# A mixture-of-experts block followed by an attended convolution: results scattered to token order instead of gathered, and no fills between the chunks of the first scatter

### Which function is being tuned?

```python
# layer 0
x = depthwise_conv7x7(input, dw_kernel) + dw_bias
x = layer_norm_over_channels(x) * ln_gamma + ln_beta      # tokens xf: (T, 128)
logits = xf @ Wg + bg                                     # 8 experts
topv, topi = top_k(logits, 2); wts = softmax(topv)
order = argsort(-wts[:, 0])                               # the sure tokens take their places first
cap = int(1.25 * T / 8)                                   # 15,680 rows for each expert
pos = place_of_the_pick_in_its_expert(order, topi); keep = pos < cap
y = gelu(rows @ W1 + b1) @ W2 + b2                        # on each expert's 15,680 rows
moe = sum over the two picks of gate * y[slot]            # gate is 0 where not kept
x = input + x_skip + layer_scale * moe
# layer 1
a_h, a_w = coordinate_attention(x)                        # means over quarters, halves and all of x
out = conv3x3(x * a_w * a_h, wc); out = batch_norm(out + bc)
return out * sigmoid(out)
```

### Which lines change?

Each row of xe carries two more numbers: the row of the output tensor yt that belongs to its token, and the expert that was its token's first choice. Empty slots carry a number out of bounds. VectorE passes the target row on with the expert's result (rows of ye have 129 numbers), adding 100,352 where the pick is a second choice. GpSimd then loads 896 result rows of each expert in turn and scatters them to yt by that number, 7 indirect transfers for a group, 18 rounds of 8 experts; the first round is in the expert stage, the other 17 in the output stage. SyncE fills yt with zeros in rounds 1 to 16 of the expert stage. The output stage loads the two picks' rows of a chunk with one plain transfer, after as many rounds as routing found the chunk to need: the highest place (spare and kept rows) that any expert has reached at the chunk's end, over 896. The fill of 128 x 3000 between the chunks of the token scatter is gone; two small GpSimd operations for each chunk number its rows. Output buffers are two instead of four.

```diff
-LULL = 3000
+ROW = C + 2
+YROW = C + 1
+NOWHERE = 1.0e9
+GROUP = 7 * 128
+FILL_ROUNDS = 16
...
+    rounds = -(-cap // GROUP)
+    first_row = E * CHK * 2 * 14 * 8
+    assert first_row * FILL_ROUNDS == 2 * tokens
+    return dict(ROUNDS=rounds, FIRST=first_row, N=n_images, T=tokens, CAP=cap, PR=pairs, J=pairs * KT, TM=tm, TILES=tiles, DROP=E * cap)
...
-        self.chunk = [sb(f"chunk{i}", [128, CHK * C]) for i in range(self.RING)]
+        self.tokens = s["T"]
+        self.chunk = [sb(f"chunk{i}", [128, CHK, ROW]) for i in range(self.RING)]
+        self.ids = sb("ids", [128, KT])
+        self.first_expert = sb("first_expert", [128, s["J"]], BF16)
+        self.numbered = sem("numbered")
...
+    def number(self, pool, n):
 
         g, ch = divmod(n, NCHK)
         i = n % self.RING
-        pool.dma_start(self.chunk[i][:], self.xn[g * 128:(g + 1) * 128, ch * CHK * C:(ch + 1) * CHK * C]
-                       ).then_inc(self.chunk_in[i], 16)
+        pool.tensor_scalar(self.chunk[i][:, :, C], self.ids[:, ch * CHK:(ch + 1) * CHK], float(g * 128 * KT), None, ALU.add)
+        pool.tensor_scalar(self.chunk[i][:, :, C + 1], self.first_expert[:, n * CHK:(n + 1) * CHK], 0.0, None, ALU.add
+                           ).then_inc(self.numbered, 1)
+
+    def load(self, pool, n):
+
+        g, ch = divmod(n, NCHK)
+        i = n % self.RING
+        pool.dma_start(self.chunk[i][:, :, 0:C], self.xn[g * 128:(g + 1) * 128, ch * CHK * C:(ch + 1) * CHK * C]
+                       .rearrange("p (j c) -> p j c", j=CHK)).then_inc(self.chunk_in[i], 16)
...
+        if n + 1 < self.chunks:
+            self.number(pool, n + 1)
+        pool.wait_ge(self.numbered, n + 2)
...
-                    in_=self.chunk[i][:, j * C:(j + 1) * C], in_offset=None,
+                    in_=self.chunk[i][:, j, :], in_offset=None,
...
+class Results:
+
+
+    RING = 3
...
+    def shape(self, q):
+
+        r, e = divmod(q, E)
+        left = self.cap - r * GROUP
+        return (128, CHK) if left >= GROUP else (left // BLOCKS, BLOCKS)
+
+    def load(self, pool, q):
+
+        r, e = divmod(q, E)
+        p, k = self.shape(q)
+        at = e * self.cap + r * GROUP
+        pool.dma_start(self.rows[q % self.RING][0:p, 0:k, :], self.ye[at:at + p * k, :].rearrange("(p k) c -> p k c", k=k)
+                       ).then_inc(self.rows_here[q % self.RING], 16)
+
+    def turn_index(self, pool, q):
+
+        p, k = self.shape(q)
+        pool.wait_ge(self.rows_here[q % self.RING], 16 * (q // self.RING + 1))
+        pool.tensor_copy(self.index[q % self.RING][0:p, 0:k], self.rows[q % self.RING][0:p, 0:k, C]).then_inc(self.index_here, 1)
+
+    def landed(self, pool, q):
+
+        i = q % self.RING
+        pool.wait_ge(self.result_out[i], 16 * sum(self.shape(h)[1] for h in range(i, q + 1, self.RING)))
+        if q % E == E - 1:
+            pool.sem_inc(self.rounds_out, 1)
+
+    def put(self, pool, q, limit, q_end):
+
+        p, k = self.shape(q)
+        if q >= 2:
+            self.landed(pool, q - 2)
+        pool.memset(self.rows[(q + 1) % self.RING][:], 0.0).then_inc(self.cleared, 1)
+        pool.wait_ge(self.cleared, q + 1)
+        if q + 1 < q_end:
+            self.load(pool, q + 1)
+        pool.wait_ge(self.index_here, q + 1)
+        for j in range(k):
+            pool.indirect_dma_start(
+                out=self.yt[:, :],
+                out_offset=bass.IndirectOffsetOnAxis(ap=self.index[q % self.RING][0:p, j:j + 1], axis=0),
+                in_=self.rows[q % self.RING][0:p, j, 0:C], in_offset=None,
+                bounds_check=limit, oob_is_err=False).then_inc(self.result_out[q % self.RING], 16)
+        if q + 1 < q_end:
+            self.turn_index(pool, q + 1)
...
+                mine = scatter.first_expert[:, j0:j0 + JS]
+                do(dve.tensor_copy(mine, pick[0][:, 1, j0:j0 + JS]))
+                for e in range(2, E):
+                    do(dve.scalar_tensor_tensor(mine, pick[0][:, e, j0:j0 + JS], float(e), mine, ALU.mult, ALU.add))
...
                     kept = runs["kept"][:, :, 1:GR]
                     do(dve.tensor_tensor(kept, kept, spare[:].unsqueeze(2).to_broadcast([128, E, GR - 1]), ALU.add))
+                    fold(most[:, 0:GR - 1], kept, ALU.max, first, GR - 1)
+                    do(dve.memset(rounds_needed[:], 1.0))
+                    do(dve.memset(most[:, GR - 1:GR], float(CAP)))
+                    for r in range(1, s["ROUNDS"]):
+                        do(dve.scalar_tensor_tensor(rounds_needed[:], most[:], float(r * GROUP), rounds_needed[:],
+                                                    ALU.is_gt, ALU.add))
+                    do(dve.tensor_copy(needed_out_rounds[:], rounds_needed[:]))
...
+            pool.memset(zeros[:], 0.0).then_inc(ident_set, 1)
             limit = pool.to_reg(DROP - 1)
+            last_row = pool.to_reg(results.last)
             for n in range(EARLY, PR * NCHK):
                 scatter.put(pool, n, limit)
-                if n > EARLY:
-                    pool.wait_ge(rested, n - EARLY)
-                pool.memset(lull[:], 0.0).then_inc(rested, 1)
             scatter.landed(pool, PR * NCHK - 1)
+            for e in range(E):
+                pool.wait_ge(tile_out[e], 2 * 16)
+            results.load(pool, 0)
+            results.turn_index(pool, 0)
+            pool.wait_ge(filled, 16 * E * FILL_ROUNDS)
+            for q in range(E):
+                results.put(pool, q, last_row, E)
...
-                    sp.wait_ge(turned, t - RING + 1)
+                    sp.wait_ge(out_ready, t - RING + 1)
...
+            def fill(e, q):
+
+                at = q * s["FIRST"] + e * per_turn
+                sp.dma_start(y_tok[bass.ds(at, per_turn), :].rearrange("(p a r) c -> p a (r c)", p=FP, r=4),
+                             zeros[:].unsqueeze(1).to_broadcast([FP, per_turn // (4 * FP), 4 * C])).then_inc(filled, 16)
+
+            sp.wait_ge(ident_set, 3)
+            for e in range(E):
+                turn(e, e, 0, True, False)
+            with sp.Fori(1, 1 + FILL_ROUNDS) as q:
+                for e in range(E):
+                    turn(q * E + e, e, q, False, False)
+                    fill(e, q)
+            with sp.Fori(1 + FILL_ROUNDS, TILES - 1) as q:
+                for e in range(E):
+                    turn(q * E + e, e, q, False, False)
+            for e in range(E):
+                turn((TILES - 1) * E + e, e, TILES - 1, False, True)
+            sp.wait_ge(filled, 16 * E * FILL_ROUNDS)
...
+                dve.tensor_scalar(second[0:TM, :], rows_in[e % RING][0:TM, :, C + 1], float(e), float(s["T"]),
+                                  ALU.not_equal, ALU.mult).then_inc(second_set, 1)
+                dve.wait_ge(second_set, t + 1)
+                dve.tensor_tensor(rows_out[e % RING][0:TM, :, C], rows_in[e % RING][0:TM, :, C], second[0:TM, :], ALU.add)
+                dve.tensor_copy(rows_out[e % RING][0:TM, :, 0:C], back_ps[0:TM, :, :]).then_inc(out_ready, 1)
...
-    OUTS = 4
+    OUTS = 2
...
+            def load_y(g, ch, first):
+                if not first:
+                    sp.wait_ge(z_ready, (g - 1) * NCHK + ch + 1)
+                elif ch == NCHK - 1:
+                    sp.wait_ge(const_turned, 10)
+                sp.wait_ge(results.rounds_out, sp.value_load(needed[0:1, bass.ds(g * NCHK + ch, 1)], min_val=1,
+                                                             max_val=s["ROUNDS"]))
+                sp.dma_start(y_pair[ch], yt_v[bass.ds(g, 1), :, :, ch * CC:(ch + 1) * CC].rearrange("g p c d -> (g p) c d")
+                             ).then_inc(y_in[ch], 16)
...
-            limit = pool.to_reg(s["DROP"] - 1)
-
-            def pair(g, first):
-                for ch in range(NCHK):
-                    n = g * NCHK + ch
-                    if not first:
-                        pool.wait_ge(z_ready, n - NCHK + 1)
-                    if n >= 3:
-
-                        pool.wait_ge(tp_done, n - 2)
-                    if not first or ch == NCHK - 1:
-
-                        pool.wait_ge(y_in[(ch + 1) % NCHK], (g + (ch + 1) // NCHK) * (2 * CHK * 16))
-                    if first and ch == NCHK - 1:
-                        pool.wait_ge(const_turned, 10)
-                    if first:
-
-                        pool.memset(y_ring[:, ch * 2 * CC:(ch + 1) * 2 * CC], 0.0).then_inc(cleared, 1)
-                        pool.wait_ge(cleared, ch + 1)
-                    for j in range(CHK):
-                        for c in range(2):
-                            pool.indirect_dma_start(
-                                out=y[ch][c][:, j * C:(j + 1) * C], out_offset=None, in_=ye[:, :],
-                                in_offset=bass.IndirectOffsetOnAxis(ap=slots[:, c, n * CHK + j:n * CHK + j + 1], axis=0),
-                                bounds_check=limit, oob_is_err=False).then_inc(y_in[ch], 16)
-
-            for g in range(PR):
-                pair(g, g == 0)
+            last_row = pool.to_reg(results.last)
```

(106 more changed lines are left out.)

### Where does the old version spend its time?

One profiled execution on the slowest core, in us unless ns is written; L12 is line 12 of the kernel. 1 busy time (PEld: TensorE's weight loads), 2 busy tenths in 40 slices (PEclk: granted clock), 3 DMA queues, 4 the chain that ended last, 5 costly groups with the idle time before them and its releaser, 6 DMA issues. The chain is left out here.

```text
span 6822.9 us, 66184 instructions
## 1 busy us (share of the span) xinstructions
PE 5131.1 (75%) x20680; PEld 2810.4 (41%) x20680; DVE 2394.6 (35%) x4770; ACT 1506.9 (22%) x3688; POOL 3467.3 (51%) x3393
## 2 busy tenths in 40 slices
PE   9999994107877877887778994677677767777777
PEld 4556674104444444444444552333333333333333
DVE  0022248951211211221112224344444445454443
ACT  2233354502222222222222331001000001110011
POOL 0000000077777777777776005665566666566561
PEclk9999997558988988889888996788888888888888
DMA  8877789713333322222222223222222212222210
GB/s 172 184 186 194 194 217 282 248 52 116 101 97 95 92 78 80 79 85 82 77 77 59 67 67 112 78 84 84 86 84 76 74 64 74 70 72 89 70 45 27
DMA packets 840396, 711.25 MB, mean 104 GB/s; under 512 B 596072, under 2 KB 681710, under 8 KB 836090
## 3 DMA queue, kind: packets, MB, share of 16 engines
q1 hardware_dynamic: 666362, 466.30, 24.9%
q0 software_dynamic: 109312, 139.69, 7.6%
q10 hardware_dynamic: 64512, 102.79, 4.3%
HBM read 440.11 MB, written 385.75 MB: 121 GB/s over the span
## 5 line engine op out<-in xcount | busy, mean ns | idle before, releaser
L1106 POOL DMA_INDIRECT y_ring<-ye,slots x1568 | 1577.3, 1006 | 949.9 <-issue 948.0
L1139 PE MATMUL cp<-padded,taps_o 128*128 128x448 f32 x4032 | 1733.8, 584 | 352.5 <-ACT outb L1205 135.4
L435 POOL DMA_INDIRECT xe<-chunk,slots x1568 | 1542.8, 984 | 477.4 <-issue 477.4
L877 PE MATMUL hid_ps<-xt,w_sb 128*128 128x448 f32 x2240 | 1080.2, 634 | 409.3 <-DVE xt L942 408.2
L1139 PEld LDWEIGHTS cp<-padded,taps_o 128*128 128x128 f32 x4032 | 811.0, 205 | 1178.8 <-issue 993.4
L923 ACT ACTIVATE hid<-hid_ps,b_cols 128x448 f32<-128x448 f32 x1120 | 702.5, 634 | 1866.5 <-PE hid_ps L877 1137.9
L885 PE MATMUL y_ps<-hid,w_sb 128*128 128x448 f32 x2240 | 900.3, 545 | 30.3 <-DVE yt L948 25.9
L877 PEld LDWEIGHTS hid_ps<-xt,w_sb 128*128 128x128 f32 x2240 | 478.2, 225 | 843.2 <-issue 697.0
L942 DVE COPY xt<-xt_ps 128x448 f32<-128x448 f32 x280 | 174.8, 624 | 1453.1 <-remote 865.3
L1205 ACT ACTIVATE outb<-cp,shift,s 128x448 f32<-128x448 f32 x224 | 162.3, 725 | 2263.9 <-PE cp L1139 1094.8
L515 POOL MEMSET zeros<- 98x512 f32 x1 | 0.5, 526 | 1108.6 <-POOLq L107 1108.6
(11 more groups left out here) (195 smaller groups left out, 3490.7 us busy)
## 6 DMA issues: line engine op xcount, KB each, us to landing
xe<-zeros SPq DMA_DIRECT2D x16, 3920.0 KB
rows_in<-xe SPq DMA_DIRECT2D x280, 224.0 KB
ye<-rows_out SPq DMA_DIRECT2D x280, 224.0 KB
xin<-in_x_dram SPq DMA_DIRECT2D x256, 196.0 KB
conv<-rows ACTq DMA_DIRECT2D x256, 196.0 KB
pix<-conv SPq DMA_DIRECT2D x224, 224.0 KB, 5.0
xn<-hat SPq DMA_DIRECT2D x112, 448.0 KB, 4.3
chunk<-xn POOLq DMA_DIRECT2D x112, 448.0 KB
```

Of the source, the lines that this page charges most:

```text
L435: pool.indirect_dma_start(out=self.xe[:, :], out_offset=bass.IndirectOffsetOnAxis(ap=self.slots[:, c, n * CHK + j:n * CHK + j + 1], axis=0 ...
L877: pe.matmul(hid_ps[f][:, 0:NT], w1_sb[e][:, f * 128:(f + 1) * 128], xt[e % 2][:], start=True, stop=True).then_inc(hid_done, 1)
L1106: pool.indirect_dma_start(out=y[ch][c][:, j * C:(j + 1) * C], out_offset=None, in_=ye[:, :], in_offset=bass.IndirectOffsetOnAxis(ap=slots[ ...
L1139: last = pe.matmul(cp[i % 2][:, 0:HB * W], taps[:, t, :], padded[b][:, img, hb * HB + kh:hb * HB + kh + HB, kw:kw + W], start=(t == 0), st ...
```

### How fast was the old version?

| | |
|---|---|
| time, median of 3 runs | 6776.05 us (6775.43 to 6777.68) |
| the profiled execution's own time | 6824.72 us |
| its span | 6822.9 us |
| busy: PE, PEld, DVE, ACT, POOL | 5131.1, 2810.4, 2394.6, 1506.9, 3467.3 us |
| mean granted TensorE clock | 0.866 |
| HBM read, written | 440.11 MB, 385.75 MB |

### What was expected?

TensorE's work and stalls were to set the expert stage's end, exposed rounds to delay the output stage: 6,776 - 670 (plain loads) + 1,120 (rounds) = 7,226, so 7,230 us, range 6,930 to 7,530.

### Faster or slower?

Slower: a run takes 23.8% more time than it did.

8411.79 us (median of 10 runs, 8384.28 to 8430.11) against 6779.21 us before: ratio 1.2382, 95% interval 1.2355 to 1.241, so slower by 24%.

The account below looks back on a forecast made before the run.

Parts of the forecast that it names:

- Taking the fill out of the token scatter: Expert stage: dropping 104 fills of 2.6 us mostly ends the scatter 270 us sooner, in slack; with added costs, 0 net.
- The wait for rounds: Output stage: first chunk needs about 14 of 18 rounds; thirteen rounds of 86 us stand exposed, adding 1,120 us.
- The gain of plain loads: Output stage: plain loads take the gathers away, 2,000 us instead of 2,670, so 670 us less.
- the attention chain: Output stage: allowed for in the estimate of 2,000 us, beside TensorE's 1,670 us of work; no size of its own.
- The way in which it could have become faster: Output stage: emptiest expert starts below slot 4,000, first chunks wait under 350 us, about 6,450 us in all; faster 0.11.

Follow-up runs that it names:

- run 788: Not a run: "had run 788" counts ScalarE's activations in the kernel before, from 1,500 to 3,500 us, or 197 tiles; no measured time belongs to it.

### Why was the prediction wrong?

The prediction was 7,230 us, at most 7,530; the kernel took 8,412. The direction was right, the size was not, by one step above all.

- **Taking the fill out of the token scatter was counted as 0 net in the expert stage. This step failed; it is the main cause of the miss and of about two thirds of the loss.** The argument was that TensorE's work and its stalls set the stage's end, not GpSimd. The stalls were taken as given, but the pause that the fill makes is what ended most of them. With it gone the expert stage ends 1,020 us later (5,169.6 us instead of 4,149.9). From 1,500 to 3,500 us ScalarE ran 199 activations, four a tile, so 50 tiles, where it had run 788, or 197 tiles; the 147 tiles that are missing, at 6.85 us each when TensorE works alone afterwards (1752 matmuls in 500 us, 24 a tile), make 1,010 us. The kernel before without the fill, and nothing else changed, took 7,934.65 us instead of 6,801.21; the kernel after with the fill put back took 7,368.46 us instead of 8,411.79. By this last run, whose expert stage ends 17 us later than that of the kernel before, what else the change adds there costs hardly anything. The scatter of tokens, which was to end 270 us sooner in slack, ended 131 us sooner (its last transfer was issued at 3,581.7 us instead of 3,712.8), and the tiles that were left behind then followed. The trace of before had the cause: VectorE's copy of xt (a tile's columns) waited 102 times, 865 us in all, on nothing that the profile shows, about once for each of the 104 fills, and 71 of these waits, 621 us, ended within half a microsecond of a fill's end. The line of the waits of the expert stage before (us in all, times, longest):

```profile
DVE xt L942 <- remote: 865.3, 102, 11.0
```

- **The wait for rounds was right in kind and too small: 1,120 us forecast, 1,396 measured.** A round was forecast at 86 us and measures 87 (a group 10.87 us, eight in a round). The number was off: the first chunk was guessed to need 14 rounds. SyncE's first load of results was let go by GpSimd's counter at 6,589.3 us, as the last full group of the 17th round had landed, so 17 of 18 are needed: at the end of the first chunk some expert has reached a place above 16 x 896 = 14,336 of 15,680. A chunk has 896 tokens, so at least 13,440 of that expert's slots are empty and lie in front; the guess had it start near slot 12,000. Sixteen rounds, not thirteen, stand exposed: 16 x 87 = 1,390 us. With nine rounds moved into the expert stage the wait fell from 1,420 to 718 us and the time to 7,660.51 us.
- **The gain of plain loads was right in kind and too small: 670 us forecast, 856 measured** from the first sum to the end. TensorE runs 97% busy there, at a granted clock of 0.98; the attention chain that was allowed for costs little.
- That these two mis-sized terms nearly cancel (450 us lost forecast, 540 measured) is luck. Without the first step the forecast would have held by it: with the fill back the kernel took 7,368.46 us, inside the range of 6,930 to 7,530. The direction was right by these two terms, which are about a third of the loss.
- The way in which it could have become faster, an emptiest expert below slot 4,000, did not occur.

**What the pause acts on** is settled only in part. Where GpSimd wrote nothing but waited for each chunk's scatters to land (1.6 us on average, a pause of 3.2 us instead of 1.8 with its other work), the kernel took 7,428.96 us; with the fill in two halves of the same total, after the eighth and the fourteenth scatter, 7,135.75 us. So a pause is enough, whatever is written in it, and its place counts: rows of eight and six scatters do better than rows of fourteen. In the run that waited for landing no long queue of transfers was left at the end of a row, yet VectorE's copies of xt still waited 696 us there up to 3,450 us. With the fill in halves the loads of tiles waited 428.9 us for the scatter itself, so part of that run's time is no longer stalls. What holds the other engines during a long row is open; no run isolated it. The Trainium skill, "SBUF — State Buffer", section "Who interferes with whom", names one contention between engines, a lock on a port pair that VectorE and GpSimd share, and says that ScalarE never waits on anyone. By that rule ScalarE would go on at its usual pace; the trace does not agree that this lock is all there is: between two activations of one tile whose matmuls had ended, ScalarE also idled 2.4 to 5 us. The matmuls of one tile in the kernel after, and three of its four activations:

```profile
2524.34 4.83 PE L1011 MATMUL hid_ps<-xt,w_sb 128*128 128x448 f32 x8 [16.00 <-DVE xt L1076]
...
2544.64 0.63 ACT L1057 ACTIVATE hid<-hid_ps,b_cols 128x448 f32<-128x448 f32 x1 [27.52 <-issue]
2549.58 0.63 ACT L1057 ACTIVATE hid<-hid_ps,b_cols 128x448 f32<-128x448 f32 x1 [4.31 <-remote]
2553.84 0.63 ACT L1057 ACTIVATE hid<-hid_ps,b_cols 128x448 f32<-128x448 f32 x1 [3.62 <-issue]
```

The Trainium skill, "Perfetto Trace Analysis", section "DMA Instruction — SWDGE (GPSIMD)", says that the record of such a transfer ends when its descriptors are written, not when the data has moved. The run that waited for landing agrees: the wait ended 1.6 us on average after the last record (154.7 us in 98 waits).

### What carries over to other kernels?

An instruction that computes nothing may be a pause that other engines live on: before counting its time as slack, look at when the waits of the other engines end against it, above all waits that the profile cannot explain. Where rows lie unevenly in their buffers, a consumer that waits for a common round waits for the latest-starting producer; take its start from the data, and put the rounds where the engine that makes them is idle. A gain in a stage (856 us here) is lost when its new producer (1,390 us) only begins with that stage.

### What did the runs show of the hardware?

With fourteen indirect transfers in a row and 1.8 us between the rows, VectorE idled 7 to 24 us between its groups of instructions (2,503 to 2,566 us of the kernel after), and ScalarE started 40 instructions from 2,500 to 3,000 us, where it started 206 in the kernel before, with 3.4 us between the rows. With a pause of 3.2 us and nothing written in it most of the loss was gone (7,428.96 us instead of 8,411.79), and there the transfers had landed 1.6 us on average after the last record of a row. From 1,500 us to its end the expert stage took 3,670 us with 1.8 us between the rows, 2,713 with 3.2, 2,650 with 3.4 (the kernel before) and 2,667 with 4.3 (the fill put back into the kernel after), so beyond some 3 us a longer pause gave nothing more here. With seven in a row and 2.2 us between there was no stall (TensorE 100% busy over 700 us, at a granted clock of 1.00); those moved results, not tokens. GpSimd's own pace was the same, about 1.28 us a transfer, in all of these.
